# Finishing chunks of a graph layer inside the edge pass, two groups behind their mixing, and storing their columns for the feed-forward

## The chip, the cores and the metric

One core of a Trainium2 chip runs the whole program. The metric is the time of one execution in microseconds of the device, and of several runs the median. The five engines are called PE (TensorE), DVE (VectorE), ACT (ScalarE), POOL (GpSimd) and SP (SyncE), as the profile does; "PEq", "SPq" and so on are their sequencers.

## What is computed

There are 6250 nodes with 256 features and 106250 edges, sorted by destination. Three branches read the normalised rows, a feed-forward reads the normalised result:

```python
xn = layernorm(x)
m  = xn[src] @ W[:256] + edge_attr @ W[256:]            # per edge
h  = segment_sum(m * norm[dst], dst) + h_bias           # norm = 1/sqrt(degree), 0 without edges
# mixing: q, k, v = split(xn @ w_qkv + b_qkv), k and v normalised by head
kv  = k^T v / N                                         # per head, over all nodes
ret = q @ kv + xn
mix = gelu(ret @ w1 + b1) @ w2 + b2 + xn
x2 = x + h + mix
# feed-forward: x3 = layernorm(x2); a router on mean(x3) picks 2 of 8 experts for all rows
out = x2 + layernorm(ffn(x3) + x3) * gamma + beta
```

All is float32 in and out. Large products are done as three products of rounded high parts and low parts ("hi", "lo").

## The kernel before

The rows are normalised first and stored as a table in DRAM. Then comes the **edge pass**. A strip is 384 edges, 128 partitions by 3 edges; a group is four strips, and each group has three sub-steps `q`, one per edge of a partition (70 groups, 210 sub-steps). For a sub-step, SP loads 512 KB of edge rows (L382) and POOL gathers four times 128 table rows (L542) into one of six slots of `ring`. PE sums the strip with a one-hot matrix (L838), and the slot is free once `s_seg` has counted that sub-step, so both loads run up to six sub-steps ahead. A group's sums are copied from PSUM by ACT (`evict`, L630), transposed (L846), copied again (`evict_t`, L635), projected with W (L852) and added by DVE to the columns `acc` of its nodes (`sums`, L1204).

Everything else of the edge pass is written into the same loop over `q`, at fixed sub-steps, once for each engine. So each engine does its part of a sub-step in program order, and a wait holds back all that stands behind it on that engine. In the first 106 sub-steps keys and values are made of tiles of 125 rows. The 25 chunks of 250 nodes are then **mixed**, one per group: SP loads the chunk's table rows and `x` rows (`mix_load`, L399 and L400, at sub-step `MIX`+3 of its own list), PE turns them at `MIX` (L925) and multiplies at `MIX`+1 and `MIX`+3 (L938, L948), ACT applies gelu, DVE adds `x` and biases and, at `MIX`+4, the product (L1246), and ACT stores these base rows (L678). `FIN` is the group at which a chunk is **finished**, `MIX` three sub-steps ahead of it. A chunk is finished when its edges are done: PE transposes its columns of `acc` and its degrees (`node_columns`, L962, L968), DVE scales and adds them to the base rows and takes the statistics (`node_rows`, L1310), one group later ACT stores the finished rows (`store_rows`, L695), and two groups later PE adds the chunk's normalised mean with eight small matmuls (`mean`, L977 and L979) and DVE sums it (`add_mean`, L1339). The finished rows are written into the buffer `xnr` of the table rows, so with four slots the load of chunk c waits until the mean of chunk c-4 is taken:

```python
sp.wait_ge(s_bd[xslot(c)], 16 * (c // XS))   # L396: base rows of c-4 stored
sp.wait_ge(s_xd[xslot(c)], 16 * (c // XS))   # L397: finished rows of c-4 stored
sp.wait_ge(s_mn, c - XS + 1)                 # L398: mean of c-4 taken
```

The last four chunks end later than one per group, since their edges come last (`DONE`); the last is mixed at sub-step 210, behind the last strip. A second path (`general`) for other distributions of edges is in the program and unused here; each engine passes over it before it waits for `s_sums`.

Then the router runs (PE L1097, a row of small DVE operations), SP loads the two experts, and the **feed-forward** goes over the 25 chunks: SP has fetched the finished rows (L463), ACT normalises them (`rows`, L750), PE turns them (`turn`, L1062), ACT and DVE split them into `xf_hi` (L755) and `xf_lo` (L1465), PE does the first product of chunk c+1 (L1074), the turn of chunk c+2 and the second product of chunk c (L1085), ACT gelu and rounding, DVE `h_lo` (L1471), POOL two residual sums, DVE and ACT the last normalisation, and SP stores 250 rows (L487).

Of the kernel before, what the change touches and what calls it, by code (L numbers as in the profile page):

```python
# [14 lines left out]
P = 128  # L15
# [37 lines left out]
XS = 4  # L53
# [10 lines left out]
assert MIX[0] >= FOLD + 7  # L64
# [9 lines left out]
def gps_layer(nc, x, src_l, dst_l, edges, wgnn, hbias, wkv_l, wq_t, bkv_l, bq_l, kln_g, kln_b, vln_g, vln_b,  # L74
              w1, b1_l, w2, b2, wr, br, fw1, fb1_l, fw2, fb2, gamma, beta, out):
    ctx = ExitStack()
    with ctx:
# [8 lines left out]
        x2_d = nc.dram_tensor("x2_rows", [N, D], F32, kind="Internal").ap()  # L86

# [10 lines left out]
        mean_c = sb("mean_c", [P, KC])  # L98
        rt = sb("rt", [1, 16, EX])
# [30 lines left out]
        sum_row = sbe("sum_row", [1, 4, D])  # L130
# [6 lines left out]
        xch = sbe("xch", [TN, XS, 2, D])  # L137
        xnr = sbe("xnr", [TN, XS, 2, D])
# [75 lines left out]
        bnx = sbx("bnx", [TN, 2, 2])  # L214

# [3 lines left out]
        DEG, MEAN = 3 * P, 3 * P + 4  # L219

        acc_flat = acc[:, :, :].rearrange("p c n -> p (c n)")
# [9 lines left out]
        def wide(ap, n, m):  # L231
# [17 lines left out]
        s_xk, s_bd = ([sem(f"s_{n}{u}") for u in range(XS)] for n in ("xk", "bd"))  # L249
# [10 lines left out]
        s_dc, s_yt, s_dr, s_sqd, s_nrm, s_x2, s_fs, s_fv, s_sdn, s_nrm2, s_r2, s_mn, s_mr, s_gl = (sem(f"s_{n}") for n in (  # L260
            "dc", "yt", "dr", "sqd", "nrm", "x2", "fs", "fv", "sdn", "nrm2", "r2", "mn", "mr", "gl"))
        s_xd = [sem(f"s_xd{u}") for u in range(XS)]
# [7 lines left out]
        s_xl2, s_xtp, s_xlb, s_xb, s_g2, s_od, s_rn, s_res, s_out = ([sem(f"s_{n}{u}") for u in range(2)] for n in (  # L270
            "xl2", "xtp", "xlb", "xb", "g2", "od", "rn", "res", "out"))
# [41 lines left out]
        def xslot(n):  # L313

            return n % XS

        def kv_rows(n):

            return 16 * (n // XS + 1)

        def mix_rows(c):

            return 16 * len(range(xslot(c), NT, XS)) + 32 * (c // XS + 1)
# [36 lines left out]
        def _(sp):  # L360
# [26 lines left out]
            def kv_load(n):  # L387
                wait_past(sp, s_xt, n - XS + 1)
                sp.dma_start(xnr[:, xslot(n), 0, :], table[n * TN:(n + 1) * TN, :]).then_inc(s_xk[xslot(n)], 16)
# [28 lines left out]
            for q in range(TS * STEPS):  # L418
# [7 lines left out]
                if mix_at(q, 3) is not None:  # L426
                    mix_load(mix_at(q, 3))
# [13 lines left out]
            def again(n):  # L441

                c = n - NC
                sp.wait_ge(s_mr, n)
                sp.wait_ge(s_xd[xslot(n)], 16 * (n // XS))
                sp.dma_start(xch[:, xslot(n), :, :], base_d[c * CN:(c + 1) * CN, :].rearrange("(t p) d -> p t d", p=TN)).then_inc(s_gl, 16)
                if n == 2 * NC - 1:
                    for u in range(XS):
                        sp.wait_ge(s_xd[u], 16 * len(range(u, 2 * NC, XS)))
# [5 lines left out]
            for u in range(XS):  # L455
                sp.wait_ge(s_xd[u], 16 * len(range(u, NC, XS)))
# [1123 lines left out]
```

## Time and profile before

| | us |
|---|---|
| runs shown, median (lowest to highest) | 1523.42 (1520.47 to 1525.26) |
| the profiled execution | 1525.68 |
| its span, first to last instruction | 1523.9 |
| normalising and table | to 54 |
| keys and values | about 54 to 600 |
| mixing and finishing | about 640 to 1190 |
| router and expert weights | to 1225 |
| feed-forward | 1225 to the end |

Busy over the span: PE 77%, POOL 62%, DVE 42%, ACT 33%. These are means over stages with different limits, so the rows below are taken from one stage each. A row of a group of instructions gives its busy time, the mean of one in ns, and after the second bar the idle time of its engine before them with what ended it. A row of a wait gives the engine and line that waited, what it waited for, the total in us, how often and the longest. A row of a time window gives its length, each engine's busy time with its instructions, then PE's granted clock as a share of full speed, the mean busy share of the 16 DMA engines and what they moved.

### The profile page before, as it was taken

How to read it: one execution, taken by the hardware profiler on the slowest of the kernel's cores; microseconds unless marked ns; L12 is line 12 of the kernel's file. 1: busy time of each engine (PE TensorE's matmuls, PEld its weight loads, DVE VectorE, ACT ScalarE, POOL GpSimd, SP SyncE). 2: the span in 40 equal slices, each digit the busy share in tenths (PEclk: the TensorE clock that was granted, in tenths of full speed). 3: DMA queues.
4: the chain of work that ended last, by engine and by line, in shares of the span. 5: the costliest groups of instructions: out<-in, count | busy, mean ns of one | idle time of the engine just before them, and what ended most of it. 6: DMA issues, size and time to landing. Idle time of an engine off the chain costs nothing.

```text
span 1523.9 us, 23389 instructions
## 1 busy us (share of the span) xinstructions
PE 1171.3 (77%) x7816; PEld 855.7 (56%) x7816; DVE 639.5 (42%) x1643; ACT 503.8 (33%) x976; POOL 937.9 (62%) x1005
## 2 busy tenths in 40 slices
PE   0168778877887786787778777778777499999997
PEld 0034444434444443365666556556555399999997
DVE  7133334343433342233444444432222356666665
ACT  5521112121211121123333333322222367667764
POOL 5577777777777777777766666666772033334333
PEclk9998998898989898778888988878777699999999
DMA  9886677777677675877777777767772340000001
GB/s 266 283 269 209 213 225 218 218 219 225 217 227 217 219 223 179 253 221 244 243 237 232 238 231 223 247 210 226 249 225 87 118 136 21 22 25 20 20 23 31
DMA packets 202033, 282.23 MB, mean 185 GB/s; under 512 B 20140, under 2 KB 172946, under 8 KB 200687
## 3 DMA queue, kind: packets, MB, share of 16 engines
q1 hardware_dynamic: 149299, 159.25, 34.2%
q0 software_dynamic: 39888, 108.97, 22.8%
q10 hardware_dynamic: 12750, 12.80, 2.6%
q8 instruction: 51, 0.84, 0.2%
q14 instruction: 45, 0.37, 0.1%
HBM read 255.35 MB, written 25.60 MB: 184 GB/s over the span
## 4 chain that ended last, share of the span: by engine, by line
PE 38%; POOL 27%; DMA 18%; issue 10%; ACT 3%; DVE 2%; SPq 1%; DVEq 0%; ACTq 0%; POOLq 0%
POOL ring L542 27%; DMA xch<-x 13%; PE bank L1074 9%; PE bank L1085 9%; PE bank L838 4%; PE bank L852 4%; DMA ring<-xn_table,src_sb 3%; PE bank L977 2%; PE bank L979 2%; PE bank L938 1%; PE bank L948 1%; PE bank L925 1%; DMA acc<-x 1%; PE bank L968 1%; PE bank L860 1%
## 5 line engine op out<-in xcount | busy, mean ns | idle before, releaser
L542 POOL DMA_INDIRECT ring<-xn_table,src_sb x831 | 806.5, 970 | 309.0 <-issue 244.9
L838 PE MATMUL bank<-ring,s 128*32 128x512 f32 x1662 | 253.7, 691 | 196.0 <-DMA ring<-xn_table,src_sb 190.9
L838 PEld LDWEIGHTS bank<-ring,s 128*32 128x32 f32 x1662 | 39.5, 114 | 264.8 <-issue 224.1
L852 PE MATMUL bank<-fl_t,wg 128*128 128x128 f32 x1120 | 184.0, 333 | 1.6 <-ACT fl_t L604 1.5
L852 PEld LDWEIGHTS bank<-fl_t,wg 128*128 128x128 f32 x1120 | 174.3, 245 | 2.3 <-ACT fl_t L604 2.3
L1204 DVE TENSOR_TENSOR acc<-acc,bank 128x96 f32 x277 | 70.7, 255 | 174.6 <-DVE acc L1204 104.1
L593 POOL TENSOR_TENSOR rx<-vex,half 125x2 f32<-125x2 f32 x25 | 17.7, 707 | 183.1 <-DVE nmx L1492 183.1
L1209 DVE TENSOR_TENSOR xt_lo<-bank,xt_hi 128x250 fp32r<-128x250 f32 (+1 forms) x75 | 37.8, 504 | 202.8 <-ACT xt_hi L604 202.8
L1074 PE MATMUL bank<-xf_hi,fw_hi 128*128 128x256 f32 x400 | 113.8, 284 | 8.9 <-DVE fw_lo L1518 5.8
L1471 DVE TENSOR_TENSOR h_lo<-h,h_hi 128x512 fp32r<-128x512 f32 x100 | 95.0, 955 | 51.3 <-ACT h_hi L604 50.8
L650 ACT ACTIVATE kvn<-xc 125x512 f32<-125x512 f32 x50 | 31.5, 630 | 249.5 <-DVE xc L1217 249.5
L1085 PE MATMUL bank<-fw_hi,h_hi 128*125 128x256 f32 x400 | 113.8, 284 | 0.0
L1074 PE MATMUL bank<-xf_lo,fw_hi 128*128 128x256 f32 x400 | 113.7, 284 | 0.0
L1074 PE MATMUL bank<-xf_hi,fw_lo 128*128 128x256 f32 x400 | 113.4, 283 | 0.0
L1085 PE MATMUL bank<-fw_hi,h_lo 128*125 128x256 f32 x400 | 111.7, 279 | 0.0
L1085 PE MATMUL bank<-fw_lo,h_hi 128*125 128x256 f32 x400 | 111.7, 279 | 0.0
L763 ACT ACTIVATE h<-bank,fb1c 128x256 f32<-128x256 f32 x200 | 83.4, 468 | 85.3 <-PE bank L1074 83.5
L604 ACT ACTIVATE xt_hi<-bank 128x250 fp32r<-128x250 f32 (+1 forms) x75 | 33.5, 447 | 218.8 <-PE bank L925 140.3
L1217 DVE TENSOR_TENSOR xc<-bank,bkv 125x512 f32<-125x512 f32 x50 | 34.6, 692 | 139.3 <-PE bank L905 135.8
L846 PEld LDWEIGHTS bank<-ident,fl 128*128 128x128 f32 x280 | 32.3, 151 | 101.1 <-ACT fl L604 66.5
L669 ACT ACTIVATE hm<-bank,bm 128x250 f32<-128x250 f32 x50 | 20.7, 466 | 189.5 <-PE bank L938 189.5
L1074 PEld LDWEIGHTS bank<-xf_hi,fw_hi 128*128 128x128 f32 x400 | 77.1, 193 | 9.4 <-DVE fw_lo L1518 5.9
(215 smaller groups left out, 2382.1 us busy)
## 6 DMA issues: line engine op xcount, KB each, us to landing
ring<-edges SPq DMA_DIRECT2D x207, 512.0 KB, 4.6
ring<-xn_table,src_sb POOLq DMA_INDIRECT x831
xnr<-xn_table SPq DMA_DIRECT2D x50, 125.0 KB
xnr<-xn_table SPq DMA_DIRECT2D x25, 250.0 KB
xch<-x SPq DMA_DIRECT2D x25, 250.0 KB
base_rows<-xch ACTq DMA_DIRECT2D x25, 250.0 KB
x_rows<-xnr ACTq DMA_DIRECT2D x25, 250.0 KB
out<-res SPq DMA_DIRECT2D x25, 250.0 KB
```

Of the source, the lines that this page charges most:

```text
L542: pool.indirect_dma_start(out=to, out_offset=None, in_=table, in_offset=bass.IndirectOffsetOnAxis(ap=index, axis=0),).then_inc(done, 16)
L604: return nc.scalar.activation(o, i, ACT.Copy)
L763: nc.scalar.activation(h32[:, f, :], bank[q][:, (f % 2) * CW:(f % 2 + 1) * CW], ACT.Gelu, bias=fb1c[:, f:f + 1]).then_inc(s_gel, 1)
L838: mm = pe.matmul(ps_seg[t % 2][j * W:(j + 1) * W, :], lhsT=s32[:, t % 3, j * TS + i, :].bitcast(F32), rhs=ring[:, u, j, :], start=i == 0, ...
L846: mm = pe.transpose(ps_t[:, c * P:(c + 1) * P], fl[:, c * P:(c + 1) * P], ident[:, :])
L852: mm = pe.matmul(ps_y[:, o * P:(o + 1) * P], lhsT=wg[:, c, o * P:(o + 1) * P], rhs=fl_t[:, c, :], start=c == 0, stop=c == 3)
L1074: mm = pe.matmul(bank[q][:, (f % 2) * CW:(f % 2 + 1) * CW], lhsT=a, rhs=b, start=n == 0, stop=n == len(ops) - 1)
L1085: mm = pe.matmul(ps_o[u][0:TN, j * D:(j + 1) * D], lhsT=a, rhs=b, start=n == 0, stop=n == len(ops) - 1)
L1204: v.tensor_tensor(acc[:, :, ds(b, W)], acc[:, :, ds(b, W)], ps_y[:, 0:3 * P].rearrange("p (c n) -> p c n", c=3)[:, :, j * W:(j + 1) * W], ...
L1209: v.tensor_tensor(xt_lo[:, :, 0:width], ps_xt[:, 0:KC * width].rearrange("p (c n) -> p c n", c=KC), xt_hi[:, :, 0:width].bitcast(F32), ALU ...
L1217: v.tensor_tensor(xc[:, :], ps_kv[0:TN, :], bkv[:, :], ALU.add).then_inc(s_xc, 1)
L1471: v.tensor_tensor(h_lo[:, u, 2 * q:2 * q + 2, :], h32[:, 2 * q:2 * q + 2, :], h_hi[:, u, 2 * q:2 * q + 2, :].bitcast(F32), ALU.subtract).t ...
```

## The change

Finished rows are written back into the chunk's own `xch` buffer, which now has six slots; `xnr` keeps two. The base store, the finished-row store and the load of a slot count on one semaphore, `s_row`, in order. The mean is no longer taken with matmuls: ACT normalises the finished rows two groups after `FIN`, PE turns them, ACT copies the turned columns out of PSUM and sums each on the way (`accum_out`), stores the columns to DRAM, and DVE adds the 25 sums once. The feed-forward fetches the columns and does not turn. Chunks are mixed five per six groups, at least two groups ahead of their finishing, and loaded three sub-steps earlier in SP's list. By the new lists `MIX` runs 114, 117, 121, 124, 128, 132, 135, 141, ... to 198, 201 (before: 114, 117, 120, ... 171, 177, 186, 195, 204, 210), and `FIN` 40, 42, 43, ... 67, 69, 71 (before 39, 40, 41, ... 66, 69, 71).

```diff
-XS = 4
+XN = 2
+XC = 6
+FIRST = -(-(FOLD + 10) // TS)
 for c in range(NC):
-    FIN.append(max(DONE[c] + 1, FIN[-1] + 1 if c else -(-(FOLD + 10) // TS)))
-MIX = [TS * g - 3 for g in FIN]
-STEPS = FIN[-1] + 3
+    FIN.append(max(DONE[c] + 1, FIN[-1] + 1 if c else 0, FIRST + 1 - (-6 * c // 5)))
+MIX = []
+for c in range(NC):
+    MIX.append(max(TS * FIRST - 3 + TS * 6 * c // 5, TS * (FIN[c - XC] + 5) if c >= XC else 0))
+STEPS = FIN[-1] + 4
...
+        xt_d = nc.dram_tensor("xt_cols", [NC, P, KC * CN], F32, kind="Internal").ap()
+        mean_p = sb("mean_p", [P, KC, NC])
-        sum_row = sbe("sum_row", [1, 4, D])
-        xch = sbe("xch", [TN, XS, 2, D])
-        xnr = sbe("xnr", [TN, XS, 2, D])
+        xch = sbe("xch", [TN, XC, 2, D])
+        xnr = sbe("xnr", [TN, XN, 2, D])
+        xle = sbe("xle", [TN, 2, D])
+        xte = sbe("xte", [P, 2, KC, CN])
+        xtl = sbx("xtl", [P, 2, KC, CN])
+        sum_row = kvn[0:1, :, :].rearrange("p a (b d) -> p (a b) d", d=D)
...
             def mix_load(c):
-                if c < XS:
+                if c < XN:
                     sp.wait_ge(s_xt, NT)
                 else:
-                    sp.wait_ge(s_bd[xslot(c)], 16 * (c // XS))
-                    sp.wait_ge(s_xd[xslot(c)], 16 * (c // XS))
-                    sp.wait_ge(s_mn, c - XS + 1)
-                sp.dma_start(xnr[:, xslot(c), :, :], pair(table)).then_inc(s_xk[xslot(c)], 16)
-                sp.dma_start(xch[:, xslot(c), :, :], pair(x)).then_inc(s_xk[xslot(c)], 16)
+                    sp.wait_ge(s_xt, NT + c - XN + 1)
+                    sp.wait_ge(s_b1, 2 * (c - XN) + 1)
+                sp.dma_start(xnr[:, c % XN, :, :], pair(table)).then_inc(s_xm[c % XN], 16)
+                if c >= XC:
+                    sp.wait_ge(s_row[xslot(c)], stored(c - XC))
+                    sp.wait_ge(s_ne, c - XC + 1)
+                sp.dma_start(xch[:, xslot(c), :, :], pair(x)).then_inc(s_row[xslot(c)], 16)
...
-                if mix_at(q, 3) is not None:
-                    mix_load(mix_at(q, 3))
+                if mix_at(q, 0) is not None:
+                    mix_load(mix_at(q, 0))
...
+            def fetch_turned(c):
+                sp.wait_ge(s_te[c % 2], 16 * (c // 2 + 1))
+                wait_past(sp, s_xfl, c - 1)
+                sp.dma_start(xtl[:, c % 2, :, :], xt_d[c, :, :].rearrange("p (o n) -> p o n", o=KC)).then_inc(s_tl[c % 2], 16)
+            fetch_turned(0)
+            for c in range(NC - XC, NC):
+                sp.wait_ge(s_row[xslot(c)], stored(c))
+            for u in range(2):
+                sp.wait_ge(s_te[u], 16 * len(range(u, NC, 2)))
+            for c in range(2):
+                fetch(c)
+            fetch_turned(1)
-            for c in range(AHEAD):
+            for c in range(2, AHEAD):
                 fetch(c)
...
-            for c in range(AHEAD, NC):
-                fetch(c)
+            fetch_turned(2)
+            for c in range(NC):
+                if c + 3 < NC:
+                    fetch_turned(c + 3)
+                if c + AHEAD < NC:
+                    fetch(c + AHEAD)
+                store(c)
...
+            def norm_rows(n):
+                act.wait_ge(s_r2, n + 1)
+                wait_past(act, s_tr, n)
+                for j in range(2):
+                    normed = nc.scalar.activation(xle[:, j, :], xch[:, xslot(n), j, :], ACT.Identity, bias=nmr2[:, 2 * c + j:2 * c + j + 1],
                                                  scale=r2[:, 2 * c + j:2 * c + j + 1])
+                normed.then_inc(s_ne, 1)
+            def keep_turned(n):
+                act.wait_ge(s_tr, n + 1)
+                wait_past(act, s_te[n % 2], 16 * (n // 2))
+                for o in range(KC):
+                    kept = nc.scalar.activation(xte[:, n % 2, o, :], ps_xt[:, o * CN:(o + 1) * CN], ACT.Copy, accum_out=mean_p[:, o, c:c + 1])
+                kept.then_inc(s_xe, 1)
+                act.wait_ge(s_xe, n + 1)
+                act.dma_start(xt_d[c, :, :].rearrange("p (o n) -> p o n", o=KC), xte[:, n % 2, :, :]).then_inc(s_te[n % 2], 16)
...
+                if i == 0 and fin_at(t, 3) is not None:
+                    keep_turned(fin_at(t, 3))
+                if i == 1 and fin_at(t, 2) is not None:
+                    norm_rows(fin_at(t, 2))
...
             def rows_hi(c, u, i):
-                act.wait_ge(s_xtp[u], i + 1)
-                copy(xf_hi[:, :, 0:CN], ps_xt[:, 0:KC * CN].rearrange("p (c n) -> p c n", c=KC)).then_inc(s_xfh, 1)
+                act.wait_ge(s_tl[u], i * 16 + (TL[u] + 16))
+                wait_past(act, s_g1, c * (FC // 2))
+                copy(xf_hi[:, :, 0:CN], xtl[:, u, :, :]).then_inc(s_xfh, 1)
...
             def turn_mix(c):
-                pe.wait_ge(s_xk[xslot(c)], mix_rows(c))
+                pe.wait_ge(s_xm[c % XN], mix_rows(c))
                 pe.wait_ge(s_xlo, NT + c)
+                wait_past(pe, s_xe, turns_before(MIX[c]))
...
-            def mean(n):
...
+            def turn_rows(n, turned):
+                pe.wait_ge(s_ne, n + 1)
+                pe.wait_ge(s_xlo, NT + turned)
+                wait_past(pe, s_xe, n)
+                for j in range(2):
+                    for o in range(KC):
+                        mm = pe.transpose(ps_xt[:, o * CN + j * TN:o * CN + (j + 1) * TN], xle[:, j, o * P:(o + 1) * P], ident[0:TN, 0:TN])
+                mm.then_inc(s_tr, 1)
...
-                    if fin_at(t, 2) is not None:
-                        mean(fin_at(t, 2))
+                if i == 2 and fin_at(t, 2) is not None:
+                    turn_rows(fin_at(t, 2), mixes_turned(q))
...
                 if not (fixed and c + 1 >= NC):
                     first(c + 1, 1 - u, i + u)
-                if not (fixed and c + 2 >= NC):
-                    turn(c + 2, u, i + 1)
                 second(c, u, i)
...
             def node_rows(n):
-                    v.wait_ge(s_bs, n + 1)
+                    v.wait_ge(s_row[u], base_out(c))
-                    x2_rows = v.scalar_tensor_tensor(xnr[:, u, j, :], ps_f[0:TN, j * D:(j + 1) * D], norm[:, 2 * c + j:2 * c + j + 1], xch[:, u, j, :],
+                    x2_rows = v.scalar_tensor_tensor(xch[:, u, j, :], ps_f[0:TN, j * D:(j + 1) * D], norm[:, 2 * c + j:2 * c + j + 1], xch[:, u, j, :],
...
-            v.wait_ge(s_mr, NC)
-            v.sem_inc(s_sums, 1)
+            v.wait_ge(s_xe, NC)
+            v.tensor_reduce(mean_c[:, :], mean_p[:, :, :], AX, ALU.add).then_inc(s_sums, 1)
...
             def rows_lo(c, u, i):
-                v.tensor_tensor(xf_lo[:, :, 0:CN], ps_xt[:, 0:KC * CN].rearrange("p (c n) -> p c n", c=KC), xf_hi[:, :, 0:CN].bitcast(F32),
-                                ALU.subtract).then_inc(s_xfl, 1)
+                v.tensor_tensor(xf_lo[:, :, 0:CN], xtl[:, u, :, :], xf_hi[:, :, 0:CN].bitcast(F32), ALU.subtract).then_inc(s_xfl, 1)
```

## Rows read from the trace of the kernel before

**Rows 1.** Windows: 100 us of keys, 100 us of mixing, the feed-forward.

```profile
350.00:450.00 100.00, 80.68 (x454) 43.92 (x452) 38.93 (x96) 19.47 (x45) 75.93 (x80) 0.91 0.71 222
760.00:860.00 100.00, 78.16 (x527) 59.57 (x526) 41.38 (x132) 32.88 (x57) 66.66 (x69) 0.83 0.76 232
1225.00:1508.00 283.00, 282.80 (x2400) 282.83 (x2401) 183.20 (x328) 191.34 (x403) 103.41 (x95) 0.99 0.12 34
```

**Rows 2.** Waits over the whole span: us in total, times, longest.

```profile
PE bank L925 <- DMA xch<-x: 63.6, 13, 8.8
...
POOL ring L542 <- PE bank L838: 50.8, 26, 7.1
```

**Rows 3.** Waits of SP's own queue over the whole span.

```profile
SPq L398 <- PE bank L979: 133.0, 16, 10.9
```

**Rows 4.** DMA issues, 150 to 350 and 760 to 860 us: KB, median us to landing.

```profile
ring<-edges SPq DMA_DIRECT2D x39, 512.0 KB, 4.1
...
ring<-edges SPq DMA_DIRECT2D x18, 512.0 KB, 13.8
```

**Rows 5.** Windows of half a microsecond: one result store alone; in the mixing stage.

```profile
1251.00:1251.50 0.50, 0.50 (x7) 0.50 (x6) 0.32 (x1) 0.00 (x0) 0.00 (x0) 1.00 0.34 96
...
885.50:886.00 0.50, 0.50 (x8) 0.50 (x5) 0.50 (x2) 0.50 (x1) 0.17 (x1) 0.85 0.34 127
```

**Rows 6.** DMA queues (q1 SP, q0 POOL, q10 ACT), 680 to 1000 us: packets, MB, share.

```profile
q1 hardware_dynamic: 36871, 36.70, 37.6%
q0 software_dynamic: 10881, 29.75, 29.8%
q10 hardware_dynamic: 9036, 9.07, 8.3%
```

**Rows 7.** The same, 640 to 1156 us.

```profile
q1 hardware_dynamic: 58710, 58.43, 36.3%
q0 software_dynamic: 17773, 48.56, 30.6%
q10 hardware_dynamic: 11730, 11.78, 7.0%
```

**Rows 8.** POOL's gathers: ns shortest, median, longest; first and last start in us.

```profile
L542 POOL DMA_INDIRECT ring<-xn_table,src_sb x831: 940/946/1866, 54.1 to 1155.4; - x167
```

**Rows 9.** Timeline of the pass's end: last full eviction, last eviction, last degrees, router.

```profile
1165.58 0.58 ACT L604 ACTIVATE fl<-bank 128x512 f32<-128x512 f32 x1
...
1173.66 0.60 ACT L604 ACTIVATE fl<-bank 128x512 f32<-128x512 f32 x1 [6.15 <-PE bank L838]
...
1187.00 0.16 DVE L1292 TENSOR_SCALAR degs<-bank 125x2 f32<-125x2 f32 x1 [1.44 <-PE bank L962]
...
1198.22 0.25 PE L1097 MATMUL bank<-wr_sb,mean_c 128*1 128x8 f32 x4 [3.81 <-DVEq L1413]
```

**Rows 10.** Groups of instructions by line and shape, whole span.

```profile
L852 PE MATMUL bank<-fl_t,wg 128*128 128x128 f32 x1120 | 184.0, 333 | 1.6 <-ACT fl_t L604 1.5
...
L1471 DVE TENSOR_TENSOR h_lo<-h,h_hi 128x512 fp32r<-128x512 f32 x100 | 95.0, 955 | 51.3 <-ACT h_hi L604 50.8
...
L977 PE MATMUL bank<-r,xnr 125*128 125x1 f32 x200 | 45.7, 298 | 3.3 <-DVE nmr L1330 3.3
...
L750 ACT ACTIVATE xl<-x,nmr,r 125x256 f32 x40 | 21.6, 589 | 0.0
...
L925 PE MATMUL bank<-ident,xnr 125*128 125x125 f32 x100 | 21.2, 351 | 63.6 <-DMA xch<-x 63.6
...
L1465 DVE TENSOR_TENSOR xf_lo<-bank,xf_hi 128x500 fp32r<-128x500 f32 x25 | 16.8, 672 | 1.9 <-ACT xf_hi L604 1.9
```

**Rows 11.** The chain that ended last, 1238 to 1262 us: one turn.

```profile
1245.11 0.43 PE bank L1062 x4
```

**Rows 12.** Timeline: a result store issued, and ACT's high part one step later.

```profile
1249.75 0.28 SPq L487 DMA_DIRECT2D out<-res  x1
...
1258.59 0.57 ACT L604 ACTIVATE xf_hi<-bank 128x500 fp32r<-128x500 f32 x1
```

More of the change, by code:

```diff
@@ L269, in gps_layer @@
             "b2w", "w1h", "w1l", "w2s", "w2h", "w2l", "bp"))
-        s_xl2, s_xtp, s_xlb, s_xb, s_g2, s_od, s_rn, s_res, s_out = ([sem(f"s_{n}{u}") for u in range(2)] for n in (
-            "xl2", "xtp", "xlb", "xb", "g2", "od", "rn", "res", "out"))
+        s_xl2, s_xlb, s_xb, s_g2, s_od, s_rn, s_res, s_out = ([sem(f"s_{n}{u}") for u in range(2)] for n in (
+            "xl2", "xlb", "xb", "g2", "od", "rn", "res", "out"))
+        s_tl, TL = s_xk[0:2], [16 * len(range(u, NT, 2 * XN)) for u in range(2)]
         s_xfh, s_xfl, s_g1, s_gel, s_hh, s_hl, s_xs, s_vx, s_rx, s_bnx, s_rg = (sem(f"s_{n}") for n in (
@@ L311, in fin_at, with kv_slot, kv_tile, kv_rows @@
             return FIN.index(t - lag) if t - lag in FIN else None
+        def kv_slot(n):
+            return n % (2 * XN)
+        def kv_tile(n):
+            return xnr[:, kv_slot(n) // 2, kv_slot(n) % 2, :]
+        def kv_rows(n):
+            return 16 * (n // (2 * XN) + 1)
         def xslot(n):
-            return n % XS
-        def kv_rows(n):
-            return 16 * (n // XS + 1)
+            return n % NC % XC
         def mix_rows(c):
-            return 16 * len(range(xslot(c), NT, XS)) + 32 * (c // XS + 1)
+            return 16 * (c // XN + 1)
+        def x_in(c):
+            return 48 * (c // XC) + 16
+        def base_out(c):
+            return 48 * (c // XC) + 32
+        def stored(n):
+            c = n % NC
+            return 48 * (c // XC + 1) if n < NC else 48 * len(range(xslot(c), NC, XC)) + 32 * (c // XC + 1)
+        def mixes_turned(q):
+            return sum(m <= q for m in MIX)
+        def turns_before(q):
+            return sum(TS * (g + 2) + 2 < q for g in FIN)
         PER_PASS = (NG - 1) * GT + TS
@@ L479, in _, with store @@
             sp.dma_start(berow[:, :], beta.partition_broadcast(TN)).then_inc(s_fb, 16)
-            for c in range(AHEAD, NC):
-                fetch(c)
-            def store(c, u, i):
-                rows = out[ds(c * CN, CN), :].rearrange("(t p) d -> p t d", p=TN)
-                sp.wait_ge(s_res[u], i + 1)
-                sp.dma_start(rows, res[:, u, :, :]).then_inc(s_out[u], 16)
-            with sp.Fori(0, NC // 2) as i:
-                for u in range(2):
-                    store(i * 2 + u, u, i)
-            store(NC - 1, 0, NC // 2)
+            def store(c):
+                rows = out[c * CN:(c + 1) * CN, :].rearrange("(t p) d -> p t d", p=TN)
+                sp.wait_ge(s_res[c % 2], c // 2 + 1)
+                sp.dma_start(rows, res[:, c % 2, :, :]).then_inc(s_out[c % 2], 16)
+            fetch_turned(2)
+            for c in range(NC):
+                if c + 3 < NC:
[3 more added lines that the diff above has]
+                store(c)
             sp.wait_ge(s_out[0], 16 * (NC - NC // 2))
@@ L954, in columns_free @@
                 wait_past(pe, s_dr, sum(g < t for g in FIN))
-                wait_past(pe, s_mr, sum(g + 2 < t for g in FIN))
             def node_columns(n):
@@ L1045, in again @@
                     pe.wait_ge(s_pv, 2 * PASSES + 1)
-                pe.wait_ge(s_mr, n)
+                pe.wait_ge(s_xe, n)
                 node_columns(n)
-                mean(n)
+                turn_rows(n, NC)
             general(pe, group, start, end, after=again)
@@ L1055, in _ @@
             ps_o = [ps_kv, ps_acc]
-            def turn(c, u, i):
-                pe.wait_ge(s_xl2[u], i * 2 + 2)
-                wait_past(pe, s_xfl, c)
-                for j in range(2):
-                    for o in range(KC):
-                        mm = pe.transpose(ps_xt[:, o * CN + j * TN:o * CN + (j + 1) * TN], xl[:, u, j, o * P:(o + 1) * P], ident[0:TN, 0:TN])
-                mm.then_inc(s_xtp[u], 1)
             def first(c, u, i):
@@ L1098, in _ @@
             mm.then_inc(s_rp, 1)
-            turn(0, 0, 0)
             pe.wait_ge(s_top, 2)
@@ L1105, in _ @@
             first(0, 0, 0)
-            turn(1, 1, 0)
             pe.wait_ge(s_w2s, 4)
@@ L1358, in _ @@
                     degree_rows(fin_at(t, 0))
-                if i == 2 and fin_at(t, 2) is not None:
-                    add_mean(fin_at(t, 2))
                 if i == 2 and 1 <= t <= NG:
```

76 lines of the change are left out of this document (32 added, 44 removed).

## The prediction, made before any run of the changed kernel

> **What bounds the kernel now.** I read the stages first, then the waits, then the transfers. One edge group is 12 gathers. While keys and values are made, POOL starts 80 gathers in 100 us, 15.0 us a group [rows 1], and neither DMA nor an engine is full: POOL's own pace is the bound. While chunks are mixed, one per group, it starts only 69 [rows 1]. The waits say where the rest goes: POOL waited 50.8 us for TensorE to give ring slots back, and TensorE waited 63.6 us in the turning of a chunk for that chunk's rows [rows 2]. SP issues those rows late, after the mean of chunk c-4: 133 us of waiting [rows 3]. That is the obvious story, and this change removes that wait.
>
> The transfers tell a second one. A 512 KB edge load lands 4.1 us after its issue in the key stage and 13.8 us in the mixing stage [rows 4], so something is queued there. With only the store of a 125-row result in flight, the mean DMA share is 0.34, about 5 of 16 engines (0.31). In the mixing stage the share often stands at that level with 127 GB/s [rows 5]. I read it so: a transfer over 125 partitions uses five engines, and these still work when the other eleven have finished.
>
> So I count bytes on those five (a 250 KB transfer is 0.256 MB). From 680 to 1000 us the ACT queue moved 9.07 MB, all 125-row stores; the chunk loads on SP's queue are as many, leaving 27.6 MB of edges beside 29.75 MB of gathers [rows 6]. Per engine: 57.4/16 + 18.1/5 = 7.21 MB in 320 us, **22.5 GB/s**. From 640 to 1156 us: loads 25 x 2 x 0.256 = 12.8 MB, stores 11.78 MB, edges and gathers 94.2 MB [rows 7], so 5.89 + 4.92 = 10.80 MB, a mean of 20.9. I take 22.5 as what the five engines give when always busy. Then the old wait hides behind them, and the mixing stage is near its DMA bound already.
>
> **The change, part by part.** *Loads three sub-steps earlier, spread five per six groups, no wait on the mean.* TensorE's 63.6 us of waits go, but the bytes stay on the five engines: after, 10.80 MB + 25 column stores of 0.256 MB over 16 engines (0.40) + three 125-row stores that used to fall behind the pass (0.15) = 11.35 MB, at 22.5 GB/s 504 us, with 6 us for the start 510 instead of 516: **6 us**. Bounds: at 20.9 GB/s 543 + 6, a loss of 33; at the pace of POOL (48.56 MB are 370 gathers [rows 7], at 100/80 = 1.25 us each 463 us, and 6) a gain of 47. I choose 22.5 because that stretch is the one with the same traffic. What is late next: edge loads, for which TensorE waits, and through the ring POOL.
>
> That the column stores spread over 16 engines I take from the edge loads, which have 128 partitions too: 524 KB in 4.1 us [rows 4] is 128 GB/s, more than the 96 of the lone 125-row store [rows 5]. "DMA: Bandwidth & Descriptors" of the Trainium skill, section "Why a DMA increments its semaphore by 16 and not by 1", says that a DMA from SP or ACT runs on the largest number of engines up to 16 that divides the slowest dimension of both sides: five for 125, sixteen for 128. By it the sum stays as it is; were these stores on five engines as well, they would add 0.88 MB to each and 39 us.
>
> *End of the pass.* Now the last chunks are mixed inside it. The last full group was evicted at 1165.58, some 9 us after POOL's last gather at 1155.4 was issued [rows 8, 9], because TensorE had just stood waiting for chunk 23's rows; after, it follows the data by some 2: **7 us** (bounds 0 and 9). From that eviction to the next 8.1 us passed, and from there 13.3 to the last degree rows [rows 9]; in both stood matmuls of mixing. Left are: eviction 0.6 twice, four transposes, a projection of 184.0/70 = 2.6 us [rows 10], a column add: about 6.6 and 6. **8.8 us** (3 to 10).
>
> *Finishing.* Per chunk the mean's eight small matmuls (at most 8 x 0.298 us) and a DVE add go; four transposes (4 x 0.351), two ScalarE scalings and two summing copies (nearest row 0.589 each [rows 10]; the sum output is not in the trace: nothing to another 0.59 each) come, and one ACT store. TensorE's exchange favours the change by at most 1 us per chunk; ScalarE gets 2.4 to 3.5 us per chunk at 33 busy of 100 [rows 1]. Hidden: 0 taken (-25 to +10). In the last chunk they are in series: scaling 1.2, turning 1.1, copies 1.2, in place of the small matmuls and part of the engines' passage over the unused general path, between 1187.00 and 1198.22 [rows 9]. **1 us** gained (-3 to +3).
>
> *Added waits.* TensorE's turning waits for ScalarE's scaled rows; behind it queue the next strips, but the scaling stands a sub-step (5 us) ahead. ScalarE's copies wait for that turning, with the transposed eviction and so the projection behind them; TensorE sums strips meanwhile. DVE's finished rows wait until the base store has landed, as they overwrite it; behind them stand the column sums. That store has four sub-steps, 20 us, against 13.8 median for edge loads in that queueing [rows 4]. SP's chunk load waits for the turning and adding of chunk c-2, edge loads behind it; these have six sub-steps. All 0; beyond 30 us of landing the third would cost a microsecond per chunk for each further one. The shared `sum_row`, used once between stages, costs nothing: nobody else uses `kvn` then.
>
> *Feed-forward.* TensorE is full there (282.8 of 283 us [rows 1]). A turn costs 0.43 us between the two products [rows 11], and 23 of the 25 lie on that path: **9.9 us** off. The high part now reads SBUF; the low part has two SBUF inputs, where a like operation beside POOL's work takes 0.955 instead of 0.672 us [rows 10]: 0.28 on a DVE busy 183 of 283 us, hidden. The columns need a fetch per chunk, issued right after the store of chunk c-1 (like 1249.75) and used in the next chunk's step (like 1258.59 [rows 12]): 8.8 us, against 4.1 for a 128-row load of double size [rows 4]. Row fetches now follow the stores too, four chunks ahead; hidden. In the prologue SP waits for the last column store before it fetches rows, while the router runs: 0 (0 to +3).
>
> **Sum.** 6 + 7 + 8.8 + 1 + 9.9 = 32.7 us. The profiled execution took 1525.7 (span 1523.9 and 1.8 around it), 2.3 above the median of the runs shown: **1493**.
>
> **Rivals.** *POOL-paced.* For it: in the key stage TensorE does more per group than five sixths of a chunk and POOL still keeps 80 [rows 1]; if the five engines reach 24.8 GB/s with a deeper queue (127/5 = 25.4 in one half microsecond [rows 5]), only POOL is left. Gain 47 + 26.7 (the other terms) = 73.7, or 63 if gathers slow to 1.28 us: 1452 to 1463, **1458**. Against: 320 us at 22.5.
>
> The Trainium skill, "DMA: Bandwidth & Descriptors", section "Rules for kernel authors", says to issue a DMA early and wait for it late, so that its fixed cost overlaps: by that alone this case would come. The windows at 0.34 speak against it.
>
> *Five engines lose: slower.* The column stores and the reordering keep them at their old mean, 20.9, over the whole pass: the data end 33 us later, the other terms give 26.7 back: 6.3 lost, **1532**. It decides at 11.35 MB / (516 + 26.7 - 6 us) = 21.1 GB/s; between 21.0 and 21.3 it is no change. For it: 0.55 MB more on each. Against: the old mean holds idle stretches after 1000 us.
>
> *Columns late.* If the fetch lands after its 8.8 us, the feed-forward gains nothing: **1503**. Against: DMA share 0.12 there [rows 1].
>
> **How the numbers follow.** Forecast 0.60 (own range 1478 to 1508, from 23.2 to 21.9 GB/s), POOL-paced 0.24, late columns 0.04, five engines near 21.1 0.05, slower 0.07. A measurement of this kernel tells about 0.3%, 4.6 us. Faster 0.88, same 0.05, slower 0.07. The range 1452 to 1514 takes in both bounds of POOL's pace and late columns, and leaves out the two last cases and the upper edge.
>
> **What would show it.** Right: no wait of the chunk's turning, but waits of the strip sums for edge loads that land in over 10 us all through the mixing stage; about 17 us per group (510 us over 30); the router's matmul some 23 us earlier; 11.25 us between chunks in the feed-forward. Wrong: 15 us per group (POOL-paced), gaps at 0.43 us between the products that remain, or DVE waiting for base stores.

## The result, and the profile after

The changed kernel takes 1488.17 us (median of 8 runs, 1482.30 to 1492.27), the kernel before, run beside it on the same chip, 1523.82 (8 runs, 1520.47 to 1527.46): a ratio of 0.9765, 95% interval 0.9744 to 0.9786, or about 36 us less, where 30 were forecast against the median of the runs shown. The profiled execution has a span of 1487.5 us, 36.4 under the 1523.9 of before.

The total hides that two terms were far off, on opposite sides. Cut at the marks of [rows 9], the two spans stand so (us; a stretch ends at the start of the event that it names, and the first one begins at the start of the span):

| stretch | before | forecast | after |
|---|---|---|---|
| to the last full group's eviction | 1165.6 | 1152.6 | 1141.4 |
| to the last eviction | 8.1 | 6.6 | 14.8 |
| to the last degree rows | 13.3 | 6.0 | 6.8 |
| to the router's matmul | 11.2 | 10.2 | 10.7 |
| to the end | 325.7 | 315.8 | 313.9 |

The timeline of the pass's end, after (start, length, engine, line, operation, and in brackets the idle time before it with what ended it):

```profile
1141.35 0.60 ACT L658 ACTIVATE fl<-bank 128x512 f32<-128x512 f32 x1 [2.81 <-PE bank L919]
...
1147.62 1.05 PE L919 MATMUL bank<-ring,s 128*32 128x512 f32 x2 [4.19 <-DMA ring<-edges]
...
1151.04 3.72 PE L933 MATMUL bank<-fl_t,wg 128*128 128x128 f32 x16
...
1156.15 0.60 ACT L658 ACTIVATE fl<-bank 128x512 f32<-128x512 f32 x1 [10.34 <-PE bank L919]
...
1158.69 2.05 PE L933 MATMUL bank<-fl_t,wg 128*128 128x128 f32 x16
...
1162.97 0.16 DVE L1359 TENSOR_SCALAR degs<-bank 125x2 f32<-125x2 f32 x1 [0.47 <-PE bank L1043]
...
1173.62 0.25 PE L1166 MATMUL bank<-wr_sb,mean_c 128*1 128x8 f32 x4 [4.09 <-DVE mean_c L1468]
```

No matmul of mixing stands there any more, as forecast. In its place TensorE waits for edge rows of the last, partial group.

In the mixing stage the waits for chunk rows are nearly gone and waits for edges have come, as forecast (waits over the whole span: total, times, longest):

```profile
PE bank L919 <- DMA ring<-edges: 76.8, 20, 9.1
...
POOL ring L596 <- PE bank L919: 25.5, 25, 4.2
...
DVE xch L1302 <- DMA xch<-x: 16.7, 7, 3.7
...
PE bank L1007 <- DMA xnr<-xn_table: 9.9, 5, 3.0
```

Where TensorE stood 63.6 us for chunk rows [rows 2] it stands 9.9, and 76.8 for edges, for which it did not wait before. POOL's wait for slots halves. The waits for edges do not cover the whole stage, though. From 640 to 880 us TensorE waited mostly for POOL's gathers (the first two rows); from 880 to 1140 us it waited for edges (the third), and no wait for gathers is listed:

```profile
PE bank L919 <- DMA ring<-xn_table,src_sb: 52.2, 22, 7.6
PE bank L919 <- DMA ring<-edges: 8.9, 2, 6.5
...
PE bank L919 <- DMA ring<-edges: 63.7, 17, 9.1
```

The chain of waits says the same for the second part; from 868 to 946 us it is almost only edge loads:

```profile
868.33 55.24 DMA ring<-edges x3
...
925.84 20.03 DMA ring<-edges
```

The windows, the first to be held against the second of [rows 1]:

```profile
760.00:860.00 100.00, 71.56 (x483) 49.70 (x482) 39.78 (x121) 39.51 (x83) 75.95 (x79) 0.86 0.84 253
...
720.00:880.00 160.00, 121.30 (x839) 84.26 (x838) 67.84 (x211) 66.28 (x141) 121.85 (x126) 0.88 0.83 254
880.00:1040.00 160.00, 107.13 (x717) 74.03 (x715) 58.13 (x175) 58.20 (x119) 114.40 (x118) 0.80 0.81 252
```

POOL starts 79 gathers in 100 us, nearly the 80 of the key stage, until about 880 us, and 118 in 160 us after that, 16.3 us a group. So POOL's own pace set the first part and the edges the second, although the edge loads landed late in both. The DMA issues from 640 to 1140 us (the first three rows are the queues of SP, POOL and ACT: packets, MB, share; then KB each and median us to landing):

```profile
q1 hardware_dynamic: 58727, 58.44, 38.8%
q0 software_dynamic: 18005, 49.18, 32.4%
q10 hardware_dynamic: 14895, 17.30, 9.8%
...
ring<-edges SPq DMA_DIRECT2D x88, 512.0 KB, 17.3
base_rows<-xch ACTq DMA_DIRECT2D x25, 250.0 KB
...
xnr<-xn_table SPq DMA_DIRECT2D x23, 250.0 KB
xch<-x SPq DMA_DIRECT2D x23, 250.0 KB
x_rows<-xch ACTq DMA_DIRECT2D x23, 250.0 KB
xt_cols<-xte ACTq DMA_DIRECT2D x21, 250.0 KB, 9.3
```

Counted as in the prediction: 21 column stores are 5.38 of ACT's 17.30 MB and leave 11.92 over 125 rows; the 46 chunk loads are 11.78; edges and gathers 95.84. One of the five engines then carried (95.84 + 5.38)/16 + (11.92 + 11.78)/5 = 6.33 + 4.74 = 11.07 MB in 500 us, 22.1 GB/s. From 640 to 1100 us, with the 125-row transfers counted by their issues in that stretch, it was 22.3, and before 21.2. Edge loads land 17.3 us after their issue, and 19.9 from 760 to 860 us, against the 13.8 of [rows 4].

In the feed-forward SP issues the result stores 11.24 us apart:

```profile
1245.52 0.28 SPq L538 DMA_DIRECT2D out<-res  x1
...
1256.76 0.28 SPq L538 DMA_DIRECT2D out<-res  x1
```

### The profile page after: what moved, and what is told of

Read it like the earlier page. It is cut to its first block, busy times and chain, and to the rows that moved or that the text cites. A ratio compares the mean times of both kernels' runs of the same rounds, so it can differ in the third digit from the quotient of the medians.

```text
span 1487.5 us, 22761 instructions
## 1 busy us (share of the span) xinstructions
PE 1107.5 (74%) x7416; PEld 783.9 (53%) x7416; DVE 637.3 (43%) x1619; ACT 548.3 (37%) x1126; POOL 939.9 (63%) x1005
## 4 chain that ended last, share of the span: by engine, by line
POOL 35%; PE 26%; DMA 20%; issue 12%; SPq 3%; DVE 2%; ACT 1%; DVEq 0%; ACTq 0%; POOLq 0%
POOL ring L596 34%; DMA ring<-edges 15%; PE bank L1145 9%; PE bank L1156 9%; DMA ring<-xn_table,src_sb 3%; PE bank L919 3%; PE bank L933 2%; SPq L423 1%; DMA acc<-x 1%; DVE st L1192 1%; SPq L443 1%; DMA xn_table<-acc 1%; PE bank L1030 1%; PE bank L1020 0%; PE bank L1049 0%
## 5 line engine op out<-in xcount | busy, mean ns | idle before, releaser
L919 PE MATMUL bank<-ring,s 128*32 128x512 f32 x1662 | 261.9, 698 | 297.3 <-DMA ring<-xn_table,src_sb 214.1
L933 PE MATMUL bank<-fl_t,wg 128*128 128x128 f32 x1120 | 175.7, 322 | 2.4 <-ACT fl_t L658 2.3
L933 PEld LDWEIGHTS bank<-fl_t,wg 128*128 128x128 f32 x1120 | 166.6, 236 | 2.8 <-ACT fl_t L658 2.8
```

The lines of the kernel that those rows point to most:

```text
L919: mm = pe.matmul(ps_seg[t % 2][j * W:(j + 1) * W, :], lhsT=s32[:, t % 3, j * TS + i, :].bitcast(F32), rhs=ring[:, u, j, :], start=i == 0, ...
L933: mm = pe.matmul(ps_y[:, o * P:(o + 1) * P], lhsT=wg[:, c, o * P:(o + 1) * P], rhs=fl_t[:, c, :], start=c == 0, stop=c == 3)
```

## The experiments

Theory: the five DMA engines that carry the 125-row transfers bound the mixing stage. Rivals: TensorE's order of work and its waits; or a limit on all bytes together. Each run was timed against the kernel before on its own chip, where that one's median was 1520.5 to 1525.5, so the ratios compare better than the medians. All ratios are to that kernel; the change itself has 0.9765 (0.9744 to 0.9786). The last two columns come from the one profile of each run: start of the last full group's eviction, and GB/s of one of the five engines from 640 to 1100 us, counted by issues as above (with cut transfers the 112-row part over 16 engines and the 13-row part over 13, so that it is then the rate of the busiest).

| run | median us | ratio (95%) | last full eviction | GB/s |
|---|---|---|---|---|
| before | 1523.8 | 1 | 1165.6 | 21.2 |
| after | 1488.2 | 0.9765 (0.9744 to 0.9786) | 1141.4 | 22.3 |
| e1 after, transfers cut | 1455.5 | 0.9543 (0.9503 to 0.9582) | 1110.2 | 16.6 |
| e2 after, one per group | 1491.2 | 0.9771 (0.9727 to 0.9815) | 1148.0 | 22.5 |
| e3 after, 125-row store twice | 1514.7 | 0.9953 (0.9923 to 0.9983) | 1169.2 | 23.3 |
| e4 after, 128-row store twice | 1497.8 | 0.9833 (0.9786 to 0.9880) | 1147.5 | 22.7 |
| e5 before, six slots | 1519.4 | 0.9961 (0.9929 to 0.9993) | 1156.3 | 21.4 |
| e6 before, transfers cut | 1490.3 | 0.9801 (0.9734 to 0.9869) | 1119.7 | 16.0 |
| e7 after, last edges cut | 1483.3 | 0.9742 (0.9694 to 0.9791) | 1138.7 | 22.4 |
| e8 after, last two mixed late | 1488.4 | 0.9773 (0.9724 to 0.9823) | 1137.5 | 22.5 |
| e9 after, loads late | 1491.0 | 0.9821 (0.9761 to 0.9880) | 1148.5 | 22.5 |
| e10 before, six slots, loads early | 1494.9 | 0.9824 (0.9759 to 0.9890) | 1134.9 | 22.5 |
| e11 after, turn put back | 1494.8 | 0.9849 (0.9782 to 0.9917) | 1140.5 | 22.3 |
| e12 as e1, one per group, loads late | 1456.6 | 0.9553 (0.9489 to 0.9618) | 1116.4 | 16.9 |

**e1: the 125-row transfers cut.** All four transfers of a chunk, here one of them, with the counts on their semaphores doubled:

```diff
-sp.dma_start(xnr[:, c % XN, :, :], pair(table)).then_inc(s_xm[c % XN], 16)
+for a, z in ((0, 112), (112, TN)):
+    sp.dma_start(xnr[a:z, c % XN, :, :], pair(table)[a:z]).then_inc(s_xm[c % XN], 16)
```

> The changed kernel with each of the four 125-row transfers of a chunk (table rows, x rows, base rows, finished rows) cut into 112 and 13 rows. Theory (five DMA engines carry the 125-row transfers and bound the mixing stage): the busiest engine carries 25 x 4 x (0.0512 - 0.0164) = 3.5 MB less of about 11.1 MB between 640 and 1140 us, so data are no longer the bound; the stage falls to POOL's pace of 1.25 us a gather: 373 gathers in 466 instead of 501 us, 35 us off, and the last edge rows land sooner: 1443 to 1455 us. Edge loads land in under 6 us. Rival 1 (TensorE's order of work bounds the stage): 1485 to 1491, POOL still at 74 to 79 gathers in 100 us. Rival 2 (all sixteen engines together, or the memory behind them, are at their limit of some 251 GB/s): no change either, as the bytes are the same, and edge loads still land in 17 us.

Measured: 1455.5 us, 33 less than the change with the same bytes moved. Both rivals said no change. Windows of this run:

```profile
720.00:880.00 160.00, 121.76 (x849) 84.02 (x841) 70.52 (x220) 68.32 (x145) 122.18 (x125) 0.88 0.90 277
880.00:1040.00 160.00, 124.14 (x846) 86.97 (x846) 69.57 (x211) 72.14 (x149) 121.91 (x125) 0.86 0.89 274
```

and its edge loads from 720 to 880 us, which landed after 19.6 us in the run of the change:

```profile
ring<-edges SPq DMA_DIRECT2D x32, 512.0 KB, 5.4
```

277 GB/s pass where 254 were all. POOL keeps 125 gathers in 160 us to the end, nearly its pace of the key stage (128): it is the bound now, and the time is that of the rival "POOL-paced" (1458), which the change itself didn't reach. "DMA: Bandwidth & Descriptors" of the Trainium skill, section "Why a DMA increments its semaphore by 16 and not by 1", says that the number of engines is the largest up to 16 that divides the slowest dimension: sixteen for 112 and thirteen for 13. The run agrees, by its 33 us. The traces of the change and of e1 bear the counts out directly. A 128-row load or column store has 16 updates of its semaphore, the counter that tells of landing, a 125-row transfer 6, its two cut parts together 30, an 89-row edge load 2 and an 88-row one 12. That fits 16, 5, 16 and 13, 1 and 11 engines, with one update more at the issue wherever fewer than 16 work.

**e3 and e4: the same bytes on five or on sixteen.** Each adds 25 stores of 250 KB from ACT:

```diff
 e3
-act.dma_start(x2_d[...], xch[:, xslot(n), :, :]).then_inc(s_row[xslot(n)], 16)
+for to in (x2_d, x3_d):
+    act.dma_start(to[...], xch[:, xslot(n), :, :]).then_inc(s_row[xslot(n)], 16)
 e4
-act.dma_start(xt_d[...], xte[:, n % 2, :, :]).then_inc(s_te[n % 2], 16)
+for to in (xt_d, xt2_d):
+    act.dma_start(to[...], xte[:, n % 2, :, :]).then_inc(s_te[n % 2], 16)
```

> The changed kernel with the finished rows (125 rows, 250 KB) stored a second time to another place. Theory (five engines): 25 x 0.0512 = 1.28 MB more on each of the five, at 22.1 GB/s 58 us, of which some 22 chunks fall inside the pass: 45 to 58 us slower, 1533 to 1546. Rival 1 (TensorE's order): 1485 to 1491. Rival 2 (a limit of all bytes, 251 GB/s): 6.4 MB are 25 us: 1510 to 1514.

> The changed kernel with the turned columns (128 partitions, 250 KB) stored a second time to another place. Theory (five engines bind, and these stores spread over sixteen): 25 x 0.016 = 0.40 MB more on each, at 22.1 GB/s 18 us, some 22 chunks inside the pass: 14 to 18 us slower, 1502 to 1506, a third of what the second store of 125 rows costs. Rival 1 (TensorE's order): 1485 to 1491. Rival 2 (a limit of all bytes): 25 us, the same as the 125-row store: 1510 to 1514.

Measured: 26.5 and 9.7 us slower than the change. The order is the theory's. The ratio (2.7, against 16/5 = 3.2) fits but is loose, as the intervals leave some 3 to 18 us for e4. Both sizes are about half of the theory's. The limit on all bytes had the first size right and said the same for the second. What was wrong is the fixed rate: with the second store the five engines carried 23.3 GB/s instead of 22.3, so 22.5 is no ceiling. Why they can do more with more to do was not settled.

**e5 and e10: the wait on the mean and the early loads alone.** The kernel before with XS = 6 (and `sum_row` on `kvn`, for the space); e10 has the second edit too:

```diff
-XS = 4
+XS = 6
...
-                if mix_at(q, 3) is not None:
-                    mix_load(mix_at(q, 3))
+                if mix_at(q, 0) is not None:
+                    mix_load(mix_at(q, 0))
```

> The kernel before with six slots for the chunks' rows instead of four, so that the load of chunk c waits for the mean of c-6, which is long taken; nothing else of the change. It is the removed wait alone. As predicted (five engines nearly full before): 6 us of data and 7 of TensorE following them, 1506 to 1512 us. Theory corrected by the runs so far (the five engines carried 21.2 GB/s each from 640 to 1100 us before, 22.3 to 23.3 in the runs with early loads, so they stood idle part of the time): 23 to 30 us less, 1492 to 1500. Rival (TensorE's 63.6 us of waits go whole): 1456 to 1475.

> The kernel before with six slots and with the loads three sub-steps earlier in SP's list: the first two parts of the change, without spread, columns or earlier mixing of the last chunks. Theory (five engines): TensorE's 49 us of waits for chunk rows with six slots alone fall under 10 us, waits for edges take their place, and the five engines carry 22 to 23 GB/s each instead of 21.4: the last full strip near 1148 us as in the run with chunks one per group, 1503 to 1512. Rival 1 (TensorE's waits go whole): 1465 to 1480. Rival 2 (the earlier place changes nothing): as six slots alone, 1516 to 1522.

Measured: the wait alone gives 6 us (0.4%, interval 0.07 to 0.7%), with early loads 1.8% (1.1 to 2.4), 27 us. TensorE's waits for chunk rows in e5:

```profile
PE bank L925 <- DMA xch<-x: 49.3, 12, 8.7
```

and in e10, with its longest wait for edges:

```profile
PE bank L838 <- DMA ring<-edges: 13.3, 7, 3.7
...
PE bank L925 <- DMA xch<-x: 12.1, 5, 4.5
```

Without the wait on the mean the rows were still late, because SP came to their load late. For e5 the theory's range "as predicted" promised 7 us too much and the corrected one 19; for e10 its range was 8 us too pessimistic, and "the waits go whole" promised 15 too much. The early loads with the old wait in place were not run. By these profiles the two parts do more for the pass than the whole change did: the last full group is evicted at 1134.9, against 1141.4.

**e6 and e12: is a late load harmful by itself?** e6 is the kernel before with the cut of e1, its waits kept. e12 is e1 with spread and early loads taken back:

```diff
-    FIN.append(max(DONE[c] + 1, FIN[-1] + 1 if c else 0, FIRST + 1 - (-6 * c // 5)))
+    FIN.append(max(DONE[c] + 1, FIN[-1] + 1 if c else 0, FIRST + 1 + c))
...
-    MIX.append(max(TS * FIRST - 3 + TS * 6 * c // 5, TS * (FIN[c - XC] + 5) if c >= XC else 0))
+    MIX.append(max(TS * FIRST - 3 + TS * c, TS * (FIN[c - XC] + 5) if c >= XC else 0))
...
-                if mix_at(q, 0) is not None:
-                    mix_load(mix_at(q, 0))
+                if mix_at(q, 3) is not None:
+                    mix_load(mix_at(q, 3))
```

> The kernel before with the four 125-row transfers of a chunk cut into 112 and 13 rows; the wait on the mean stays. Theory (five engines are the bound, and the wait on the mean costs only because rows then take 9 to 14 us to land): rows land in about 5 us, TensorE's wait for them falls from 63.6 us to under 15, POOL keeps its 1.26 us a gather, the last full strip is evicted near 1112 instead of 1165.6: 1465 to 1476 us. Rival (the late issue behind the mean is the bound by itself): TensorE still waits over 40 us for chunk rows, 1495 to 1515.

> The changed kernel with the four 125-row transfers cut into 112 and 13 rows, and with chunks one per group and loads three sub-steps later, as before: the spread and the early loads taken back where the transfers are cut. Theory (spread and early loads are worth something only as they keep five full DMA engines busy): nothing is lost, 1450 to 1461 us, POOL at 63 gathers in 80 us all through the stage. Rival (they are worth something of their own, as the loads come late for TensorE or the work of a whole chunk in one group delays the strips): 1465 to 1480, TensorE waiting for chunk rows over 20 us in all.

In e6 SP waits for the mean as long as ever:

```profile
SPq L398 <- PE bank L983: 127.1, 16, 10.2
```

and TensorE for the rows behind it hardly at all:

```profile
PE bank L929 <- DMA xch<-x: 1.6, 1, 1.6
```

The last full group comes 46 us earlier with the old wait in place. The median, 1490.3 (1480.1 to 1498.7), lies 14 us over the theory's range and 5 us under the rival's, whose sign, over 40 us of waits for rows, is absent. The pass ended 8 us later than expected; the rest lies between the profiled run (span 1478.3) and the median, and stays open. e12 came out at e1's time, 1456.6 and 1455.5, at 286 GB/s:

```profile
720.00:880.00 160.00, 125.27 (x890) 89.34 (x889) 76.65 (x241) 76.68 (x165) 121.95 (x125) 0.89 0.93 286
880.00:1040.00 160.00, 124.42 (x902) 89.89 (x901) 73.47 (x214) 76.38 (x158) 121.90 (x126) 0.90 0.94 287
```

So where the transfers are cut, spread and early loads are worth nothing that shows.

**e2 and e9: spread and early loads taken back in the change.** The first two edits of e12 and its last one, each alone.

> The changed kernel with chunks mixed one per group, as before, instead of five per six groups. Theory (five engines): a group with a whole chunk puts 0.197 + 0.221 = 0.418 MB on each of the five, 18.9 us at 22.1 GB/s, against 17.2 us with five sixths of a chunk; 25 such groups and then some 6 at POOL's 15 us: 562 against 532 us, so 20 to 30 us slower: 1508 to 1518. Rival (the gain of the edge pass came from the wait on the mean that is gone, not from the spread): 1485 to 1491.

> The changed kernel with the loads of a chunk's rows put back three sub-steps in SP's list, to where they stood before. Theory (rows land in 9 to 18 us in that queueing, so a load some 15 us ahead comes late whatever it waited for): TensorE waits again for chunk rows, 20 to 50 us in all, part of them in place of its waits for edges: 4 to 12 us slower, 1492 to 1500. Rival (the wait on the mean alone made the rows late): no such waits, 1485 to 1491.

By the medians each is 3 us slower, by the ratios e2 is 1 us and e9 some 8 us slower, and both intervals overlap the change's. e2's theory is refuted in size; its five engines carried 22.5 GB/s, but the pass lost only 6.6 us at the last full group. e9's theory, 4 to 12 us, is neither shown nor refuted by its time; its sign, the waits for chunk rows, is there, and longer than forecast. In e9 TensorE waits ten times as long for chunk rows as in the change:

```profile
PE bank L1007 <- DMA xnr<-xn_table: 96.1, 17, 14.7
```

and its waits for edges are gone from the list: one wait stands in the other's place, at 22.3 and 22.5 GB/s.

**e7 and e8: the tail.** e7 cuts the three edge loads of the partial group into 80 rows and the rest (the waits on their semaphores raised to match), e8 mixes the last two chunks where they were.

```diff
 e7
+for a, z in ((0, 80), (80, rows.shape[0])):
+    sp.dma_start(ring[a:z, u, 0, D:2 * D], rows[a:z]).then_inc(s_e[u], 16)
 e8
+MIX[-2:] = [204, 210]
```

> The changed kernel with the edge rows of the last, partial group (three loads of 89, 89 and 88 rows) cut into 80 and the rest. Theory (89 rows have no divisor up to 16 but 1, so each load is the work of one of the five queued engines and lands 21 us after its issue): the last eviction comes 3 to 8 us sooner after the one before it (14.8 us now): 1480 to 1485. Rival (the delay is the order of work and the half clock of TensorE there): 1486 to 1490, still 14 to 15 us between the last two evictions.

> The changed kernel with the last two chunks mixed at sub-steps 204 and 210, where they were before, instead of 198 and 201. Theory (mixing out of the tail is worth 8.8 us): 6 to 9 us slower, 1494 to 1497, with 12 to 14 us from the last eviction to the last degree rows instead of 6.8. Rival (the tail waits for the last edge rows in any case): within 2 us, 1486 to 1490.

e7's tail:

```profile
1138.68 0.60 ACT L659 ACTIVATE fl<-bank 128x512 f32<-128x512 f32 x1 [2.67 <-PE bank L920]
...
1146.02 0.60 ACT L659 ACTIVATE fl<-bank 128x512 f32<-128x512 f32 x1 [3.40 <-PE bank L920]
...
1153.21 0.16 DVE L1360 TENSOR_SCALAR degs<-bank 125x2 f32<-125x2 f32 x1 [0.48 <-PE bank L1044]
```

7.3 us between the last two evictions instead of 14.8, and 14.5 to the degrees instead of 21.6. The semaphore updates in the traces tell why: in the change the two 89-row loads landed 17.0 and 21.0 us after their issue, in e7 the cut ones 6.6 and 5.5. The third load, 88 rows, is not the work of one engine as the theory had it, but TensorE did not wait for it. The last eviction comes 10 us earlier in e7, the median is 5 lower, but the intervals overlap, so the size isn't settled. A late landing costs only where TensorE is ready for it: in e2 and e9 the uncut second loads took 11.8 and 15.0 us, landed before the full group was through, and the last two evictions stand 7.3 us apart as in e7. e8 gave no difference in the total, as its rival said: 8.0 and 11.8 us there, 19.8 to the degrees, against 21.6 in the change. But its reason was not that of the rival: there SP loads the last chunk's rows behind the last edges, which were issued earlier and landed before TensorE needed them, and the tail holds the mixing instead.

**e11: the turn put back.** Four transposes of ready rows between the two products, 23 times, into a bank that nobody reads:

```diff
+for j in range(2):
+    for o in range(KC):
+        pe.transpose(ps_xt[...], x2[:, j, o * P:(o + 1) * P], ident[0:TN, 0:TN])
 second(c, u, i)
```

> The changed kernel with four more transposes between the two products of a chunk in the feed-forward, 23 times, of rows that lie ready and into a bank that nobody reads: TensorE's work of the old turn without its waits. Theory (the turn lies on the path): 0.43 us each, 9.9 us slower, 1496 to 1500, and 11.68 us between result stores instead of 11.24. Rival (the feed-forward's gain lies in its beginning or in the splitting): 1486 to 1491.

```profile
1256.22 0.28 SPq L538 DMA_DIRECT2D out<-res  x1
...
1279.42 0.28 SPq L538 DMA_DIRECT2D out<-res  x1
```

Two chunks in 23.20 us, 11.60 each instead of 11.24: 0.36 us a turn, 8.3 over 23. From router to end the span takes 323.0 us, 9.1 more than the change; the median is 6.6 higher, by the ratios 13, with a wide interval.

## Why the prediction was right or wrong, step by step

**The bound** was read rightly from the half-empty DMA share: five engines. e1, e12 and the pair e3 and e4 show it, and the profile of e6 shows that the wait on the mean, the obvious story, costs next to nothing where rows land quickly. But in the change it set the pace only from about 880 us on; ahead of that POOL did. Two small readings were off: from 680 to 1000 us 33 chunk loads were issued beside 35 stores, not as many, and from 640 to 1156 us 48, not 50. That makes 22.3 and 20.8 GB/s of the 22.5 and 20.9.

**"Then the old wait hides behind them"** was wrong as put. With the wait and the late loads the five engines carried less, 21.2 GB/s instead of 22.3, and taking both away gave 27 us in e10. The shortfall lies at the end of the pass: counted in the same way the kernel before has 22.0 from 640 to 960 us, as the change has, but 19.1 from 960 to 1120, where the change has 22.6. Whether the engines stood idle there or only had shorter queues, the record doesn't tell. The prediction's own sum had the gain in it: 10.80 MB at 22.5 instead of 20.9 are 36 us, of which it gave 18 back to the column stores, 7 to three late stores and 6 to the start. "DMA: Bandwidth & Descriptors" of the Trainium skill, section "Rules for kernel authors", tells to issue a DMA early and wait for it late. e5 and e10 agree: the missing wait alone gave 6 us, with the earlier place in SP's list 27. e12 shows that beside cut transfers it pays nothing.

**6 us of data and 7 of following** should have made the last full eviction 13 us earlier; it was 24.2. The 22.5 GB/s was good (22.1 to 1140 us), and so were the 2 us by which the eviction should follow the data: by the semaphore updates the last edge rows of a full group landed at 1139.9, 1.5 us ahead of the eviction. The term was mis-sized in its bytes, by counting all 11.35 MB behind 640 us and ahead of the last strip: 11.07 MB had passed by 1140 us. The loads of the first two chunks were issued before 640 us (0.20 MB), and two finished-row stores and four column stores, for which no strip waits, after 1140 us (0.17); somewhat more edges and gathers than counted take a part of that back. The missing 0.28 MB are some 13 us at 22.1, about the difference of 11.2. The column stores were 18 us in the sum; a second set of them cost 9.7 (e4), and from e10 to e2, which differ in the columns, the buffers and the place of the last chunks, the last full group moves by 13.

**8.8 us in the tail** came out as nothing: 21.4 us from the last full eviction to the degrees before, 21.6 after. Mixing did leave it, and the second part fell from 13.3 to 6.8 as forecast (6.0), but the last edge rows came late. The prediction asked what is late next, answered "edge loads", and did not follow that answer into the last group. Its second load was issued from 1126.5 us on, landed 21 us later, and TensorE waited for it until 1147.6. Its two semaphore updates tell of a single engine (e1). "DMA: Bandwidth & Descriptors" of the Trainium skill, section "Why a DMA increments its semaphore by 16 and not by 1", says that such loads take the lowest-numbered engines; by that the one is among the five, which no trace here shows. e7 shows the late landing to come from the single engine, without settling what it cost: with these loads cut 14.5 us remain of the 21.6, against 12.6 forecast.

**1 us for finishing** measured 0.6. **9.9 us in the feed-forward** measured 11.8 from router to end, all of it behind the first product's first matmul; the turn itself is 8 to 9 of that (e11), and what gave the rest is open.

**Added waits at 0.** DVE waited 16.7 us in all for `x` rows and TensorE 9.9 for table rows, both short each time; no wait for base stores showed. In e2, with chunks closer together, that feared wait of DVE came (104.7 us over 15 times) and cost at most a few us.

**What would show it.** Edge landing, router and feed-forward came as listed; the waits for edges came too, but from 820 us on and not all through the stage. "17 us per group" missed: up to 880 us a group took 15.2 us at POOL's pace, which the list gave to the rival, and 16.3 behind it. Edge loads landed late from the start, but they are issued up to six slots ahead, and it was POOL's gathers for which TensorE waited then (52.2 us against 8.9). That the edges' lead in the ring was used up by 880 us would explain the change; it was not tested.

So the total of 36.4 us against 32.7 rests on 11 us too little in the pass and 9 too much in the tail. That the two nearly cancel was luck.

## What to carry to other kernels

Count the bytes on the busiest DMA engine, not on all sixteen; where transfers over 125 partitions fill five engines, cutting each into 112 and 13 rows was worth 33 us on top of the change and 2%, some 30 us, without it, with no schedule touched. The total of an engine's waits is not what their removal saves: taking away most of 63.6 us of waits gave 27 (e10), and the 96 us of waits in e9 cost some 3 to 8. When a stage gets shorter, look at its last, odd-sized transfers, and count only those bytes for which something waits.

## What the runs showed of the hardware that was not expected

The five engines have no fixed rate: 21.2 and 21.4 GB/s with late loads (before, e5), 22.3 to 22.7 in most runs with whole transfers, 23.3 with a second 125-row store (e3). After TensorE had stood waiting in the tail, its granted clock was 0.50, the 1.2 GHz level, from 1150 to 1155 us, and the projection of 16 matmuls took 3.72 us there and 2.05 some 8 us later:

```profile
1145.00:1150.00 5.00, 2.38 (x8) 1.53 (x9) 0.00 (x0) 0.81 (x2) 0.00 (x0) 0.87 0.08 29
1150.00:1155.00 5.00, 5.00 (x24) 4.65 (x23) 0.20 (x2) 0.00 (x0) 0.00 (x0) 0.50 0.00 0
```

In e7, where TensorE did not wait, the first of the two took 2.00 us:

```profile
1143.01 2.00 PE L934 MATMUL bank<-fl_t,wg 128*128 128x128 f32 x16
```

So a late last load costs its wait and then the slower work behind it, 1.7 us here.
